# A Mamba-2 layer with a routed feed-forward on one core: y products on four tiles of TensorE's array, squares ahead of output products, and first-step work moved into the lookup stage

### What is the reference?

```python
gi = sum(abs(x)[..., None] <= thresholds, -1)             # lookup: delta and zero point of each element
xq = (clip(round(x / d) + zp, 0, 31) - zp) * d            # quantised input
proj = xq @ in_proj_w.T                                   # gate, x, B, C, dt
xBC = silu(causal_conv4(xBC) + conv_b)
dt = softplus(dt + dt_bias);  cum = cumsum(dt * A)        # along the 32 steps of a chunk
scores = (C @ B.T) * tril(exp(cum_i - cum_j)) * dt        # 32 x 32 for each head and chunk
y = scores @ x + D * x                                    # the y products
g = y * silu(gate)
g = g * rsqrt(mean(g * g over the 1024 channels of a group) + 1e-5) * norm_w
x = x + g @ out_w.T                                       # then the feed-forward is added
```

### Which lines change?

- **y products.** Each of the 8 products of a slot is split over the rows of its contraction: rows 0 to 63 make the 64 tokens of those two sequences in ps_T, rows 64 to 127 the other 64 in ps_Y, so 16 matmuls of 64 rows x 64 channels x 64 columns stand for 8 of 128 x 64 x 128. bd shrinks from four to two blocks of columns. VectorE reads y out of two banks, with two instructions of 128x256 in place of one of 128x512, and transposes into ps_T wait until y has been read.
- **Squares.** `square_sums` runs ahead of slot 1's output products, into ps_T and not ps_G; the variance is read before slot 1's y, and `scale_and_add` moves from slot 2 to the end of slot 1.
- **Scans.** The scan for a pair runs at the end of the odd slot ahead of it, its rows are fetched in that slot, and that of pair 0 ahead of slot 0's y.
- **Waits of the y products** stand ahead of the last matmul of the group of matmuls before them (`ahead`).
- **First step.** The dt projection of the first half runs in the middle of the last lookup, the first dt values are computed on VectorE and ScalarE in the tail of the lookups, and the quantisation of the last piece moves into slots 1 to 4 of the first group. The dt values of the second half spread over groups 0 and 1.

The diff, cut to its core:

```diff
@@ -155,7 +156,7 @@
         wbc = mx("wbc", [P, WBC])
         wbh, wbl = mx("wbh", [P, 2 * HID], F32R), mx("wbl", [P, 2 * HID], F32R)
         y2 = mx("y2", [P, HALF])
-        bd = mx("bd", [P, NB, HT * PH * L])
+        bd = mx("bd", [P, 2, HT * PH * L])
...
@@ -377,14 +381,16 @@
                     wait(sp, y_done, g * SLOTS + 2 * pair)
                     for q in range(NB):
                         at = slice(q * L, (q + 1) * L)
-                        sp.dma_start(bd[at, q, :], sco[at, :]).then_inc(bd_in, 16)
+                        sp.dma_start(bd[at, q % 2, :], sco[at, :]).then_inc(bd_in, 16)
 
                 for s in range(SLOTS):
                     n = g * SLOTS + s
-                    if s % 2 == 0 and not (is_at(g, 0) and s == 0):
-                        if is_at(g, GROUPS) and s == 0:
+                    if s == 0 and not is_at(g, 0):
+                        if is_at(g, GROUPS):
                             sp.wait_ge(dat_out, 32)
-                        load_rows(s // 2)
+                        load_rows(0)
+                    if s % 2 and s < SLOTS - 1:
+                        load_rows((s + 1) // 2)
                     wait(sp, wl_done, 2 * n + 1)
                     sp.dma_start(wraw[:, s % 2, :], w_raw[d * SLOTS + s + AHEAD]).then_inc(raw_in[s % 2], 16)
                     wait(sp, y2_done, n - 1)
@@ -395,14 +401,17 @@
                         sp.wait_ge(bc_act, 2 * (g + 1))
                         sp.wait_ge(wbl_done, g + 1)
                         sp.dma_start(wbc[:, :], w_bc[d + 1]).then_inc(wbc_in, 16)
-                    if is_at(g, 0) and s == 1:
+                    if is_at(g, 0) and s == 0:
                         store_rows(0)
                         sp.wait_ge(dat_out, 16)
                         load_rows(0)
-                        spread_scores(0)
-                    if is_at(g, 0) and s == SLOTS - 1:
+                    if is_at(g, 0) and s == 5:
+                        sp.wait_ge(xl_done, PIECES)
+                        sp.dma_start(acc[:, :, :], x_rows).then_inc(acc_in, 16)
+                        sp.dma_start(wl[:, :, :], w2).then_inc(lin_in, 16)
+                    if is_at(g, 1) and s == SLOTS - 1:
                         store_rows(1)
-                    if s % 2 == 0 and not (is_at(g, 0) and s == 0):
+                    if s % 2 == 0:
                         spread_scores(s // 2)
 
             run_groups(sp, group)
...
@@ -462,6 +471,8 @@
                                                     ALU.subtract).then_inc(wl_done, 1)
                     if s == 0 and is_at(g, 0):
                         continue
+                    if s == 1 and not is_at(g, 0):
+                        root(g)
                     pool.wait_ge(gsq_done, n)
                     src = gsq[:, :]
                     if s == 1:
@@ -471,8 +482,6 @@
                     else:
                         pool.wait_ge(gacc_done, n - 1)
                         nc.gpsimd.tensor_tensor(gacc[:, :], gacc[:, :], src, ALU.add).then_inc(gacc_done, 1)
-                    if s == 1 and not is_at(g, 0):
-                        root(g)
                 if half == 2:
...
@@ -525,11 +536,13 @@
                                  wdl[:, k * H:(k + 1) * H]) for k in range(K)])
                 mm.then_inc(dtp_done, 1)
 
-            def lookup(i, b):
+            def lookup(i, b, midway=None):
 
                 wait(pe, dz_done, i - 1)
                 banks = ((pX, pG, pT, pY), pO)[b]
                 for g in range(LG):
+                    if midway and g == LG // 2:
+                        midway()
                     if g in BY_ACT:
                         pe.wait_ge(act_mask, len(BY_ACT) * i + BY_ACT.index(g) + 1)
                     else:
@@ -545,18 +558,21 @@
             pe.wait_ge(look_done, 2)
             for i in range(2):
                 lookup(i, i)
-            with pe.Fori(1, PIECES // 2) as i:
+            with pe.Fori(1, PIECES // 2 - 1) as i:
                 for b in range(2):
                     lookup(2 * i + b, b)
+
+            def first_steps():
+                pe.wait_ge(xl_done, K)
+                pe.wait_ge(dz_done, PIECES - 1)
+                dt_projection(0)
+
+            lookup(PIECES - 2, 0)
+            lookup(PIECES - 1, 1, midway=first_steps)
 
             def group(g, half):
                 first = is_at(g, 0)
                 new_half = first or is_at(g, GROUPS)
-                if first:
-                    pe.wait_ge(xl_done, K)
-                    pe.wait_ge(dz_done, PIECES - 1)
-                if is_at(g, GROUPS):
-                    pe.wait_ge(xl_done, PIECES)
                 for s in range(SLOTS if half < 2 else 2):
                     n = g * SLOTS + s
                     own = half < 2
...
@@ -586,51 +603,59 @@
                             pe.wait_ge(bc_conv, 2 * g + 2)
                         else:
                             pe.wait_ge(gate_done, n)
+                        pe.wait_ge(wl_done, 2 * n + 1)
+                        project(pG, wh[:, b0, HID:2 * HID], wl_[:, b0, HID:2 * HID], half).then_inc(g_proj, 1)
+
+                    def turn_x():
+                        pe.wait_ge(xs_done, n)
+                        wait(pe, y2_done, n - 1)
                         if s == 2:
                             wait(pe, var_read, g)
-                        pe.wait_ge(wl_done, 2 * n + 1)
-                        project(pG, wh[:, b0, HID:2 * HID], wl_[:, b0, HID:2 * HID], half).then_inc(g_proj, 1)
-
...
                             pe.wait_ge(dtz_done, 3)
-                        if first and s == SLOTS - 1:
+                        if s == 0 and not first and not is_at(g, 1):
                             pe.wait_ge(dat_done, 2)
                         for j in range(HT):
                             mm = pe.transpose(pT[:, j * P:(j + 1) * P], xs[:, b1, j * P:(j + 1) * P], ident[:, :])
                         mm.then_inc(t_done, 1)
 
-                    def y_products():
-
-                        pairs, e0 = (g * PAIRS + (s - 1) // 2 + 1, ((s - 1) % 2) * HEADS) if s else (g * PAIRS, HEADS)
-                        pe.wait_ge(xt_done, n)
-                        pe.wait_ge(bd_in, 16 * NB * pairs)
+                    def y_waits():
+                        pe.wait_ge(bd_in, 16 * NB * (g * PAIRS + (s - 1) // 2 + 1 if s else g * PAIRS))
                         if s == 1:
                             pe.wait_ge(cb_done, g + 1)
+                            wait(pe, var_read, g)
                         else:
                             wait(pe, y2_done, n - 1)
+                        if first and s == 5:
+                            pe.wait_ge(dtz_done, 3)
+                        if is_at(g, 1) and s == SLOTS - 1:
+                            pe.wait_ge(dat_done, 2)
+                        pe.wait_ge(xt_done, n)
+
+                    def y_products():
+                        e0 = ((s - 1) % 2) * HEADS
                         for j in range(HT):
                             for e in range(HEADS):
                                 at = (j * PH + e0 + e) * L
-                                mm = pe.matmul(pY[e * HP:(e + 1) * HP, j * P:(j + 1) * P],
-                                               xt[:, b1, j, e * HP:(e + 1) * HP], bd[:, :, at:at + L],
-                                               start=True, stop=True)
+                                for r in range(2):
+                                    own_rows = slice(r * HALF_P, (r + 1) * HALF_P)
+                                    mm = pe.matmul(
+                                        y_banks[r][e * HP:(e + 1) * HP, j * HALF_P:(j + 1) * HALF_P],
+                                        xt[own_rows, b1, j, e * HP:(e + 1) * HP], bd[own_rows, :, at:at + L],
+                                        start=True, stop=True)
                         mm.then_inc(y_done, 1)
 
                     def turn_dt(h):
                         pe.wait_ge(dts_done, h + 1)
-                        pe.wait_ge(xt_done, n)
+                        wait(pe, xt_done, n)
                         for j in range(HT):
...
@@ -641,7 +666,7 @@
                         for j in range(HT):
                             at = slice(j * P, (j + 1) * P)
                             mm = three(pO[j][:, :], [(gh[:, b0, at], gl[:, b0, at], woh[:, b0, :], wol[:, b0, :])],
-                                       start=(c == 0), stop=(c == SLOTS - 1))
+                                       start=(c == 0), stop=(c == SLOTS - 1), ahead=ahead if j == HT - 1 else None)
                         mm.then_inc(o_done, 1)
 
...
@@ -654,10 +679,9 @@
 
                     def square_sums():
                         wait(pe, gacc_done, SLOTS * g)
-                        if own:
-                            pe.wait_ge(gate_done, n + 1)
+                        pe.wait_ge(xt_done, n if own else n - 1)
                         for j in range(HT):
```

(151 more changed lines are left out.)

87 lines of the change are left out of this document (38 added, 49 removed).

### Where does the old version spend its time?

How to read it: one execution, slowest core, us unless ns; L and a number is a source line. 1 busy time by engine, 2 the same in 40 slices (tenths; PEclk the granted TensorE clock), 3 DMA queues, 4 the chain that set the end, 5 groups by cost and what they waited for, 6 DMA issues and landing times.

```text
span 1858.8 us, 31486 instructions
## 1 busy us (share of the span) xinstructions
PE 1759.0 (95%) x11072; PEld 1380.7 (74%) x11072; DVE 1382.0 (74%) x1756; ACT 1096.2 (59%) x1611; POOL 587.3 (32%) x420
## 2 busy tenths in 40 slices
PE   6896789999999999999999999999999999889998
PEld 3445667777787777777777777777778787668887
DVE  6896587877777777777777777777877777648774
ACT  6864456666667666666576766666666667542111
POOL 0001233343334343434344434343343434300000
PEclk9997899999999999999999999999999999999999
DMA  7313233333324242433334334333332334321000
GB/s 177 84 24 121 79 97 103 91 102 91 102 91 110 85 134 81 122 91 101 103 93 147 114 85 129 89 105 102 91 102 91 102 91 116 98 86 42 11 11 17
DMA packets 100239, 172.45 MB, mean 93 GB/s; under 512 B 15152, under 2 KB 48176, under 8 KB 99936
## 3 DMA queue, kind: packets, MB, share of 16 engines
q1 hardware_dynamic: 99616, 169.73, 31.6%
q0 software_dynamic: 576, 2.10, 0.3%
HBM read 152.37 MB, written 2.62 MB: 83 GB/s over the span
## 4 chain that ended last, share of the span: by engine, by line
PE 77%; DVE 11%; issue 5%; ACT 3%; POOL 2%; DMA 1%; SPq 0%; DVEq 0%; POOLq 0%; ACTq 0%
PE ps_O L509 8%; PE ps_O L510 8%; PE ps_O L511 8%; PE ps_Y L620 7%; PE ps_X L509 7%; PE ps_X L511 6%; PE ps_X L510 6%; PE ps_G L511 6%; PE ps_G L509 6%; PE ps_G L510 5%; PE ps_T L605 2%; DVE acc L1309 2%; DVE gl L1112 2%; DVE fall L1331 1%; DVE mk L1151 1%
## 5 line engine op out<-in xcount | busy, mean ns | idle before, releaser
L461 POOL TENSOR_TENSOR wl_<-wraw,wh 128x512 fp32r<-128x512 f32 x256 | 370.7, 1469 | 406.4 <-ACT wh L839 406.4
L473 POOL TENSOR_TENSOR gacc<-gacc,gsq 128x512 f32<-128x512 f32 x112 | 172.6, 1541 | 538.2 <-ACT gsq L1019 538.2
L1266 DVE SCALAR_TENSOR_TENSOR xc<-ps_X,wo,xc 128x496 f32<-128x496 f32 (+2 forms) x384 | 275.4, 717 | 63.6 <-ACT xc L970 54.1
L509 PE MATMUL ps_X<-xh,wh 128*128 128x512 f32 x512 | 217.0, 424 | 12.6 <-DVE xc L1266 12.6
L509 PE MATMUL ps_O<-woh,gh 128*128 128x512 f32 x512 | 204.2, 399 | 25.9 <-DVE gl L1112 15.9
L1016 ACT ACTIVATE gh<-gg 128x512 fp32r<-128x512 f32 x128 | 80.6, 630 | 228.6 <-DVE gg L1286 228.6
L509 PE MATMUL ps_G<-xh,wh 128*128 128x512 f32 x512 | 210.6, 411 | 0.0
L511 PE MATMUL ps_X<-xh,wl_ 128*128 128x512 f32 x512 | 204.1, 399 | 0.0
L510 PE MATMUL ps_X<-xl,wh 128*128 128x512 f32 x512 | 203.4, 397 | 0.0
L510 PE MATMUL ps_O<-wol,gh 128*128 128x512 f32 x512 | 201.1, 393 | 0.0
L511 PE MATMUL ps_G<-xh,wl_ 128*128 128x512 f32 x512 | 200.8, 392 | 0.0
(11 more groups left out here) (303 smaller groups left out, 3633.3 us busy)
## 6 DMA issues: line engine op xcount, KB each, us to landing
wraw<-in_w_raw SPq DMA_DIRECT2D x130, 512.0 KB, 3.6
wo<-in_w_out SPq DMA_DIRECT2D x130, 259.5 KB, 3.7
da_rows<-row_store SPq DMA_DIRECT2D x256, 64.0 KB, 3.2
bd<-sco SPq DMA_DIRECT2D x256, 64.0 KB, 2.0
wbc<-in_w_bc SPq DMA_DIRECT2D x17, 517.0 KB, 6.0
xr<-in_x_cols SPq DMA_DIRECT2D x32, 256.0 KB, 6.2
stage<-in_w SPq DMA_DIRECT2D x4, 896.0 KB, 5.0
stage<-in_w2t SPq DMA_DIRECT2D x4, 896.0 KB, 5.3
```

Source lines behind the costliest of these rows:

```text
L461: nc.gpsimd.tensor_tensor(wl_[:, b1, cols], wraw[:, b1, cols], wh[:, b1, cols].bitcast(F32), ALU.subtract).then_inc(wl_done, 1)
L473: nc.gpsimd.tensor_tensor(gacc[:, :], gacc[:, :], src, ALU.add).then_inc(gacc_done, 1)
L509: pe.matmul(dst, sh, mh, start=(start and i == 0), stop=False)
L1266: ins = nc.vector.scalar_tensor_tensor(out=d[:, :, k:], in0=src[:, :, :L - k], scalar=w[:, CK - 1 - k:CK - k], in1=d[:, :, k:], op0=ALU.mu ...
```

### What were the times without the change?

| what | us |
|---|---|
| time, median of 3 runs | 1862.21 |
| the profiled execution's own time | 1860.69 |
| its span | 1858.8 |
| TensorE (PE) busy | 1759.0 (95%) |
| VectorE (DVE) busy | 1382.0 (74%) |
| ScalarE (ACT) busy | 1096.2 (59%) |
| y products L620, PE busy, whole span | 140.9, 2048 records, mean 280 ns each |
| y eviction L1282 on DVE, 128 of them | 95.6, mean 747 ns |
| scan L1331 and cb at group start, DVE | 1.22 and 1.18 each (one read off each) |
| one reciprocal of 128x512, DVE | 3.35 |
| longest wait of PE before a y product, at slot 1 of the first group | 14.3 |
| PE busy, 300 to 400 us and 500 to 1000 us | 97.98 of 100, 493.62 of 500 |

### What happened to the run time?

New time over old: 0.9592, so faster.

The changed kernel takes 1784.49 us (median of 4 runs, 1781.4 to 1793.78) against 1861.88 us before: a ratio of 0.9592 with a 95% interval of 0.9562 to 0.9622, 77.4 us less. The profiled execution was the slowest of the four, with a span of 1792.0 us.

What follows compares the result with a forecast made beforehand. The prediction took TensorE to bound the mixer. First group 18, group boundaries 17 and y products 27 us sum to 62 us, giving 1800 us, range 1752 to 1860 us.

Steps and rivals of the forecast that it cites:

- TensorE bounds the mixer: Between the first group and the end TensorE waits for little, so only its own work and few waits left count.
- First group, 18 us forecast: 150 to 210 us: TensorE idle 27.2 us; an earlier dt chain takes back 14 us, the higher clock about 4 us.
- Group boundaries, 17 us forecast: Output products waited 9.9 and 9.3 us in 15 groups; moved squares and an earlier root remove most, 17 us.
- y products, 27 us forecast: 128 slots of y products on four tiles: 30 us counted of 69, less 3 us for VectorE's second read.
- full gain: y products: four tiles load and run side by side, a slot falls from 1.09 to 0.55 us, giving back 69 us.
- The premise under that term: y products: cost follows the loaded weight columns, not the streamed ones; one column costs as much as 128, 131 ns.
- The way to the other side: y products: the four tiles' loads are serial, 1.09 us more in each of 128 slots, near 1965 us; slower 0.19.
- the milder form: y products: tile loads cost 0.4 us more in a slot and the kernel ends at 1878 us.
- The second read of y on VectorE, 3 us forecast: VectorE reads y a second time, which seldom ends a wait; 3 us taken off the y products' gain.

### Why was the prediction right, and where it was not?

The largest single cause of the measured 77.4 us, worth half of it, is the y products. With that part alone put back in the changed kernel it took 1823.4 us and not 1784.5, 38.9 us, and with that part alone in the kernel before it took 1823.3 us, 38.5 us less than before. The other half is the squares, 20.7 us alone, and the rest of the change, 17.8 us, nearly all of it first-step work. The kernel was forecast at 1800 us, between 1752 and 1860; it took 1784.5.

- **TensorE bounds the mixer: right.** What TensorE does in a slot, and the few waits that stop it, turned into most of the time. From 500 to 1500 us the changed kernel keeps it busy for 992.6 of 1000 us. In the middle of the mixer a group (read off one VectorE instruction, from each group to the next) takes 88.6 us before, 87.1 with the squares alone changed, 85.7 with the y products alone changed and 84.6 us with the whole change.
- **First group, 18 us forecast: the total came true, its terms did not.** By difference it is 17.8 us: 77.4 less 38.9 for the y products and 20.7 for the squares. Two kernels that differ by the first step and the moved scans and waits alone, the one with only the squares changed and the one with only the y products put back, took 1841.1 and 1823.4 us, 17.7 us apart. In the middle of the mixer a group takes 87.1 and 87.3 us in them, so the moved scans and waits bring nothing there. The forecast took back half of the idle time, 14 us, and 4 us by the clock. In the changed kernel TensorE's idle time from 139 to 250 us fell by 21.4 us, from 32.2 to 10.8, its granted clock over that stretch rose from 0.83 to 0.89, and the first y was read at 175.05 us and not at 197.38, 22 us earlier. Part of such a lead is lost again in the second group. Between the two kernels just named it was 27.5 us at the first read of y (199.66 and 172.17 us) and 18.5 us at VectorE's product of y and gate for the 16th slot (371.44 and 352.99 us). VectorE now computes most dt values of the second half in the second group, and in the changed kernel two x projections there wait 1.4 and 2.7 us for its taps; the rest of the loss was not traced. That the sum met 18 us is in part luck.
- **Group boundaries, 17 us forecast: right.** The squares alone in the kernel before brought 20.7 us (1841.1 us). Both waits of the output products, 19.2 us from 300 to 1700 us, went but for 0.9 us. The squares still take their time on TensorE (14.2 us from 300 to 1640 us), but they now fill the time in which it used to wait for gl (the low part of gated y, which the output products read), and the root and the scaling are early enough that the next group's output products find their banks free. What the forecast lacked is a wait that this part helps to cause in the full change. Scaling and scan together hold VectorE for 4.7 us ahead of slot 2's taps, and the next x projection waits 0.5 us for them in each of 15 groups.
- **y products, 27 us forecast: the term that was sized wrongly.** The forecast weighed full gain (four tiles side by side, 69 us), nothing and loss to 30 us, less 3 us for VectorE. The full side came true, in a smaller size: a slot fell from 1.02 to 0.62 us, not from 1.09 to 0.55, which is 51 us over 128 slots, and 39 us of it reached the end. 7.4 us of the missing 12 stand in the trace as that new wait: x projections waited 12.9 us for VectorE's taps in the changed kernel and 5.5 us with the y products put back. Where the other 5 us went is not settled; in the middle of the mixer the wait explains the whole shortfall (2.7 us gained in a group, 3.2 less 0.5). With the y products alone changed the profiled execution falls 14 us short of 51, and the traces name about 10: 3.2 us of waiting for the dt values to leave the shared bank, 1.1 us for the read of y, 2.2 us more for acc, and 4.0 us behind VectorE's product of y and gate for the last slot, where the same work took 255.9 us at a granted clock of 0.95 and 251.9 us at 0.97 before.
- **The premise under that term was wrong.** The prediction read from a product with one streamed column, which cost as much as one with 128, that the loaded weight columns set the cost. That holds for weights of 128 columns. The y products load 64 columns and two of them run side by side (in the kernel before the loads of the two heads start 0.01 us apart, and the next pair 0.11 us later), and what showed was their streamed columns: the kernel before with 64 columns streamed in place of 128, all loads kept, took 1813.5 us, 0.62 us in a slot. Had this been seen, serial loads would have looked less likely and 0.62 us more so.
- **The way to the other side, serial tiles: real, but set by the order of the program.** The forecast had 1965 us for fully serial tiles (its own terms, 140 less 35 us, give 1967) and 1878 us for 0.4 us more in a slot. The changed kernel with its 16 products ordered tile after tile needed 1.47 us in a slot, 0.45 more than before, and 1877.3 us, slower than before: the milder form. Ordered row half after row half, so that only column neighbours alternate, it needed 0.91 us and 1812.9 us. The change puts the row halves innermost and the two heads next, so four products in a row lie on four tiles.
- **The second read of y on VectorE, 3 us forecast.** Two reads of 0.48 and 0.47 us stand for one of 0.75 us, 0.2 us more in a slot on an engine that has room (busy from 74% to 79% of the span). It was not priced by itself. About 9 us cover it together with the shared bank, the moved waits and a lower clock: with a block of 0.62 us, one bank and one read of y (the kernel with 64 columns streamed) 47.6 us were gained, with a block of 0.62 us, two banks and two reads 38.5 us.

The Trainium skill, TensorEngine Tiling (Array Packing), section Instruction Overhead, warns not to take the tiling factor from a dimension that is already small, and says that a matmul with one column takes as long as one with 60. With weights of 128 columns a record here took 131 ns for one streamed column and for 128 alike, so one column is no cheaper, as the page says, and the flat stretch reaches beyond its 60. This case takes the factor from 128 streamed columns down to 64, where the cost still fell with them, from 1.02 to 0.62 us a slot; no run here streamed fewer columns on small tiles, so none shows where that ends.

### What carries over to other kernels?

What small products gain on four tiles hangs on their order, and neighbours in it should lie on different tiles: the same 16 products cost 0.62, 0.91 or 1.47 us by their order alone, where the 8 large ones took 1.02 us. Before a cost is put down to weight loads, compare products of the same weight shape with different streamed lengths; a row with 128x128 weights says nothing of weights with 64 columns. Work that a bound engine must do anyway, such as the squares here, goes where that engine waits, and each cut on that engine should be checked for the wait that it uncovers: here scaling and scan, moved together ahead of the taps on VectorE, cost nothing until the y products became shorter.

### What did the runs show of the hardware?

- Records on four tiles start within about 0.02 us of each other and sets of four every 0.06 us, with weight loads of 0.13 to 0.14 us in flight on all four at once.
- At the turns from 128x128 products to smaller tiles shown here the weight loads sit idle for 0.35 to 0.37 us, the same for 128x64 and 64x64 tiles, and also where the waits stand ahead of the last matmul before it. The matmuls lose less, as the timeline of TensorE in the kernel after shows:

```profile
541.59 0.39 PE L522 MATMUL ps_O<-woh,gl 128*128 128x512 f32 x1
541.91 0.27 PE L644 MATMUL ps_T<-bd,xt 64*64 64x64 f32 x1
```

  The first y product starts 0.32 us after the last output product, where output products follow each other every 0.23 us: 0.09 us at the turn, 12 us over 128 slots.
- Times of the changed kernel spread over 12 us (1781.4 to 1793.8) where those before spread over 1.3 us. The spread goes with the granted clock: spans of 1792.0, 1783.2, 1782.3 and 1779.6 us had mean clocks of 0.983, 0.988, 0.989 and 0.991. In the slowest run, which is the profiled one, the granted clock fell to 0.52 from 220 to 230 us, with TensorE busy throughout, and to 0.66 from 320 to 330 us, where TensorE was idle for 2.7 us; why it fell in this run more than in the others is not shown.
